# Query and key halves stored together: a part-outermost layout for q and k between projection and attention

## The diff under test

`qd` and `kd` both become `[part, b * h * d, m, token]`, with the high and low part outermost. The buffers `hi` and `lo` become one buffer `both` with four slots of (2, 512), and one store of 512 KB takes a slot out once its low half is written; a slot is freed by one store and no longer by two. In `attend` a load of q, which brought 64 partitions (both parts), becomes two loads of 32 partitions; the k loads keep their number and size.

```diff
-        hi = sb("hi", [P, SLOTS, BLK], F32R)
-        lo = sb("lo", [P, SLOTS, BLK], F32R)
+        both = sb("both", [P, SLOTS, 2, BLK], F32R)
...
-                        for part, stage, ready in ((0, hi, hi_ready), (1, lo, lo_ready)):
-                            sp.wait_ge(ready, blk * NG + n + 1)
-                            src = stage[:, n % SLOTS, :].bitcast(F32)
-                            if m % 2 == 0:
-                                dst = qd[bass.ds(b, 1), 4 * ft:4 * ft + 4, bass.ds(c, 1), part * DH:(part + 1) * DH, m // 2, :]
-                                dst = dst.rearrange("b h c d t -> (b c h) d t")
-                            else:
-                                dst = kd[bass.ds(b, 1), 4 * ft:4 * ft + 4, part * DH:(part + 1) * DH, m // 2, bass.ds(c * BLK, BLK)]
-                                dst = dst.rearrange("b h d t -> (b h) d t")
-                            sp.dma_start(dst, src).then_inc(out_slot[n % SLOTS], 16)
+                        sp.wait_ge(lo_ready, blk * NG + n + 1)
+                        dst = (qd, kd)[m % 2][:, bass.ds(b * (H * DH) + ft * P, P), m // 2, bass.ds(c * BLK, BLK)]
+                        sp.dma_start(dst.rearrange("s p t -> p s t"), both[:, n % SLOTS, :, :].bitcast(F32)).then_inc(out_slot[n % SLOTS], 16)
...
-                        act.wait_ge(out_slot[n % SLOTS], (i * (NG // SLOTS) + n // SLOTS) * 32 + 32)
-                        act.activation(hi[:, n % SLOTS, :], p_proj[n % 4][:, :], ACT.Copy,
+                        act.wait_ge(out_slot[n % SLOTS], (i * (NG // SLOTS) + n // SLOTS) * 16 + 16)
+                        act.activation(both[:, n % SLOTS, 0, :], p_proj[n % 4][:, :], ACT.Copy,
                                        scale=Q_SCALE if (n // KT) % 2 == 0 else 1.0).then_inc(hi_ready, 1)
...
-                    dve.scalar_tensor_tensor(lo[:, n % SLOTS, :], p_proj[n % 4][:, :], Q_SCALE if (n // KT) % 2 == 0 else 1.0,
-                                             hi[:, n % SLOTS, :].bitcast(F32), ALU.mult, ALU.subtract).then_inc(lo_ready, 1)
+                    dve.scalar_tensor_tensor(both[:, n % SLOTS, 1, :], p_proj[n % 4][:, :], Q_SCALE if (n // KT) % 2 == 0 else 1.0,
+                                             both[:, n % SLOTS, 0, :].bitcast(F32), ALU.mult, ALU.subtract).then_inc(lo_ready, 1)
...
                                 sp.dma_start(k[r:r + DH, bass.ds(new_head % 2, 1), :, :].bitcast(F32).rearrange("p o m t -> p (o m) t"),
-                                             kd[bass.ds(new_head, 1), part * DH:(part + 1) * DH, :, :].rearrange("o p m t -> (o p) m t"))\
-                                  .then_inc(k_in, 16)
+                                             kd[part, bass.ds(new_head * DH, DH), :, :]).then_inc(k_in, 16)
                     for dup in range(2):
-                        sp.dma_start(q[t][dup * 64:dup * 64 + 64, :, :].bitcast(F32),
-                                     qd[bass.ds(i, 1), :, :, t * P:(t + 1) * P].rearrange("o p m t -> (o p) m t")).then_inc(q_in[t], 16)
+                        for part in range(2):
+                            r = dup * 64 + part * DH
+                            sp.dma_start(q[t][r:r + DH, :, :].bitcast(F32),
+                                         qd[part, bass.ds(g * DH, DH), :, bass.ds(c * BLK + t * P, P)]).then_inc(q_in[t], 16)
...
-                    pe.wait_ge(q_in[t], i * 32 + 32)
+                    pe.wait_ge(q_in[t], i * 64 + 64)
...
-    qd = dram("qd", [B, H, BPB, 2 * DH, 2, BLK])
-    kd = dram("kd", [B, H, 2 * DH, 2, S])
+    qd = dram("qd", [2, B * H * DH, 2, S])
+    kd = dram("kd", [2, B * H * DH, 2, S])
```

More of the change, by code:

```diff
@@ L184, in _ @@
             for j in range(SLOTS):
-                sp.wait_ge(out_slot[j], NBLK * NG // SLOTS * 32 + 32)
+                sp.wait_ge(out_slot[j], NBLK * NG // SLOTS * 16 + 16)
             sp.wait_ge(v_out, NBLK * 16 + 16)
@@ L302, in _ @@
             for j in range(SLOTS):
-                act.sem_inc(out_slot[j], 32)
+                act.sem_inc(out_slot[j], 16)
             act.sem_inc(v_out, 16)
@@ L570, in _, with loads @@
         def _(sp):
-            def loads(i, new_head=None, v_head=None):
+            def loads(g, c, new_head=None, v_head=None):
+                i = g * BPB + c
                 for t in range(TPB):
@@ L602, in _ @@
             sp.dma_start(lamb[:, :], lam.broadcast_to([P, H])).then_inc(lam_in, 16)
-            loads(0, new_head=0, v_head=0)
-            for i in range(1, BPB):
-                loads(i)
+            loads(0, 0, new_head=0, v_head=0)
+            for c in range(1, BPB):
+                loads(0, c)
             with sp.Fori(1, HEADS) as g:
-                loads(g * BPB, new_head=g)
-                loads(g * BPB + 1, v_head=g)
+                loads(g, 0, new_head=g)
+                loads(g, 1, v_head=g)
                 with sp.Fori(2, BPB) as c:
-                    loads(g * BPB + c)
+                    loads(g, c)
             for n in range(PAIRS - 5, PAIRS):
@@ L1391, in build @@
     project(nc, x, (wq1, wk1, wq2, wk2, wv), wr, xe, xnt_d, qd, kd, vd, gate_d)
-    attend(nc, qd.rearrange("b h c p m t -> (b h c) p m t"), kd.rearrange("b h p m t -> (b h) p m t"),
-           vd.rearrange("b h p t d -> (b h) p t d"), lam, od.rearrange("(b c t p) (h d) -> b c t p h d", b=B, c=BPB, t=TPB, h=H))
+    attend(nc, qd, kd, vd.rearrange("b h p t d -> (b h) p t d"), lam, od.rearrange("(b c t p) (h d) -> b c t p h d", b=B, c=BPB, t=TPB, h=H))
     shared(nc, xnt_d, gate_d, wsg, wsu, wsd, acc)
```

## What the kernel has to compute

```python
xn = _layernorm(x)
q1, k1, q2, k2, v = (heads(xn @ w.T) for w in (q1_w, k1_w, q2_w, k2_w, v_w))   # 16 heads of 32
attn1 = softmax(q1 @ k1.T / sqrt(32))
attn2 = softmax(q2 @ k2.T / sqrt(32))
o = (attn1 - lam * attn2) @ v
x + o @ o_w.T + ffn(xn)        # ffn: 32 routed experts, top 4, and a shared one
```

## The kernel as it stood

| | before |
|---|---|
| time, median of 3 (us) | 5255.65 (5250.22 to 5259.54) |
| the profiled execution's own time (us) | 5261.32 |
| its span (us) | 5259.7 |
| mean granted TensorE clock | 0.967 |
| busy: PE, DVE, ACT, POOL | 94%, 70%, 65%, 52% |
| first and last q store issued in `project` (us) | 42.4 and 781.7 |
| first and last q load issued in `attend` (us) | 821.4 and 4022.9 |
| q load in `attend`: size, median from issue to landing | 64 KB, 2.3 us |

### One profiled run, no edit

The page is one execution under the profiler, slowest core; times in us unless marked ns, Lnnn a source line. Parts: engine busy times, 40 slices in busy tenths (PEclk is TensorE's granted clock), DMA queues, the critical chain, the costliest instruction groups (busy, mean ns, idle before and its releaser), DMA issues. The chain is left out here.

```text
span 5259.7 us, 117838 instructions
## 1 busy us (share of the span) xinstructions
PE 4960.7 (94%) x36176; PEld 3781.3 (72%) x36176; DVE 3657.9 (70%) x7302; ACT 3394.0 (65%) x4858; POOL 2756.0 (52%) x2779
## 2 busy tenths in 40 slices
PE   5877876999999999999999999999999999999998
PEld 4655654777777777777777777777776899998776
DVE  3322226999999999999999999999998422222115
ACT  2212215999999999999999999999998311111111
POOL 2121114778777877778777877787776000000110
PEclk8888887999999999999999999999999999998999
DMA  5433432211211211211211121121121201002977
GB/s 195 140 123 128 141 119 77 46 43 42 57 44 41 58 43 42 57 41 44 53 46 43 42 57 44 41 58 43 42 57 31 86 36 36 36 34 93 279 236 265
DMA packets 401199, 412.74 MB, mean 78 GB/s; under 512 B 105715, under 2 KB 313587, under 8 KB 395008
## 3 DMA queue, kind: packets, MB, share of 16 engines
q1 hardware_dynamic: 363776, 365.65, 24.3%
q0 software_dynamic: 16256, 21.30, 1.5%
q10 hardware_dynamic: 21120, 25.17, 1.4%
HBM read 281.50 MB, written 160.71 MB: 84 GB/s over the span
## 5 line engine op out<-in xcount | busy, mean ns | idle before, releaser
L720 ACT ACTIVATE attend_p<-attend_p,attend_nmax 128x2048 f32<-128x2048 f32 x1024 | 2057.3, 2009 | 199.8 <-DVE attend_p L754 199.8
L650 PE MATMUL attend_p_t<-attend_ident,attend_p 128*128 128x128 f32 x8192 | 1655.0, 279 | 9.1 <-ACT attend_aT L714 2.3
L628 PE MATMUL attend_p_s<-attend_k,attend_q 128*128 (+1 forms) x4096 | 1462.8, 438 | 35.8 <-DMA attend_q<-qd 33.6
L650 PEld LDWEIGHTS attend_p_t<-attend_ident,attend_p 128*128 128x128 f32 x8192 | 1061.1, 140 | 489.0 <-ACT attend_aT L714 238.2
L754 DVE TENSOR_SCALAR_CACHE_REDUCE attend_p<-attend_p_s,attend_low 128x1024 f32<-128x1024 f32 x1024 | 1303.9, 1273 | 60.8 <-PE attend_p_s L628 60.4
L754 DVE TENSOR_SCALAR_CACHE_REDUCE attend_p<-attend_p_s 128x1024 f32<-128x1024 f32 x1024 | 1243.7, 1215 | 61.0 <-PE attend_p_s L628 61.0
L653 PE MATMUL attend_p_t<-attend_ident,attend_p 128*128 128x128 f32 x4608 | 1068.5, 273 | 0.0
L714 ACT ACTIVATE attend_aT<-attend_p_t 128x512 f32<-128x512 f32 x1664 | 938.6, 589 | 68.1 <-PE attend_p_t L653 66.4
L830 POOL TENSOR_TENSOR attend_p<-attend_p,attend_coef 128x1024 f32<-128x1024 f32 x512 | 968.6, 1892 | 0.0
L829 POOL TENSOR_TENSOR attend_p<-attend_p 128x512 f32<-128x512 f32 x512 | 783.4, 1530 | 40.1
L628 PEld LDWEIGHTS attend_p_s<-attend_k,attend_q 128*128 128x128 f32 x4096 | 621.5, 192 | 95.0 <-DVE attend_p L754 58.4
(11 more groups left out here) (169 smaller groups left out, 6782.7 us busy)
## 6 DMA issues: line engine op xcount, KB each, us to landing
attend_k<-kd SPq DMA_DIRECT2D x128, 512.0 KB, 8.0
attend_q<-qd SPq DMA_DIRECT2D x1024, 64.0 KB, 2.3
experts_ewg<-in_wge SPq DMA_DIRECT2D x32, 704.0 KB, 6.1
experts_ewu<-in_wue SPq DMA_DIRECT2D x32, 704.0 KB, 7.4
qd<-project_hi SPq DMA_DIRECT2D x64, 256.0 KB
qd<-project_lo SPq DMA_DIRECT2D x64, 256.0 KB
kd<-project_hi SPq DMA_DIRECT2D x64, 256.0 KB
kd<-project_lo SPq DMA_DIRECT2D x64, 256.0 KB
```

Of the source, the lines that this page charges most:

```text
L628: last = pe.matmul(p_s[n % 2][:, c * 512:(c + 1) * 512], q[t][:, n // 2, :], k[:, bass.ds((i // BPB) % 2, 1), n // 2, at:at + 512].rearran ...
L650: last = pe.matmul(p_t[n % 2][:, c, :], p[t][0][:, at:at + P], ident[:, :], start=True, stop=added, is_transpose=True)
L720: act.activation(p[t][m][:, :], p[t][m][:, :], ACT.Exp, bias=nmax[:, t, m:m + 1], scale=-1.0, accum_out=sums[:, t, m:m + 1]).then_inc(expd, 1)
```

## Forecast, written ahead of the run

The prediction took q and k stores to bound projection before the change and TensorE after it: blocks of 69 us, 27 less, over seven and a half blocks save 203 us. Likeliest 5050 us, 5000 to 5120 us in 8 of 10.

## Measured

The edit saved 5.3% of the run time.

The changed kernel takes 4977.42 us (median, 4977.22 to 4978.77) against 5257.59 us (5250.22 to 5269.26): a ratio of 0.9466, 95% interval 0.9448 to 0.9484, or 280 us less. The forecast was 5050 us (5000 to 5120): the way was right, the gain was larger than the range allowed.

The account below looks back on a forecast made before the run.

Parts of the forecast that it names:

- The stores set the pace, on four of sixteen engines, and would move to all: Projection stage: q and k stores at 100 GB/s take 84 us of a 96 us block; new store expected on sixteen engines.
- The new store was put at about 2 us: Projection stage: a 512 KB store at the burst's rate lands in about 2 us, well before its buffer is wanted.
- All traffic of a block is some 45 us, below TensorE's own work, so TensorE bounds the new block: Projection stage: some 13 MB per block take about 45 us on the DMA engines, under TensorE's 64 us.
- TensorE's work is 64 us a block, with 5 us of block boundary 69 us, out of 96: Projection stage: TensorE's 64 us at full clock plus some 5 us of boundary make the period 69 us, 27 less.
- the eight slices of 12 us: Projection stage before the change: eight profile slices of 12 us between bursts were read as a block of 96 us.
- Seven and a half blocks' worth, 203 us: Whole projection stage: 27 us less per block over seven and a half blocks saves 203 us.
- Twice as many q loads cost nothing: Attention: q loads double in number with the same bytes, issued a turn of four tiles ahead; cost put at zero.
- Low waiting for high and one larger transfer holding a slot could cost 2 us a block: Projection stage, the case against: stores stay on four engines and a block takes 2 us more, so 5270 us; slower 0.03.

## Afterwards

### Why the direction was right and the size too small

**The cause.** The old q and k stores had four heads as the outermost dimension of their destination and ran at about 100 GB/s with a quarter of the DMA engines' time in use, while bursts with other transfers in the same stage reached 290 GB/s at 90% or more. 8.4 MB of q and k per block then set the pace of `project`: 94.6 us a block, with TensorE busy some 73 us of it and a mean granted clock of 0.86. The new stores have 128 rows outermost, and a block takes 61.7 us with TensorE busy all of it. Runs on the chip settle that the outermost count is the cause. With the new layout and two stores of 256 KB as before the kernel took 4979.23 us, against 4977.42 with the whole change. One unused row per head in that kernel, which makes the outermost count four again, brought it back to 5259.38 us. A spare row per two heads, an outermost count of two, halved the rate to 51 GB/s and gave 5896.3 us. The old layout with four stores per group, of 32 rows each, gave 4980.42 us. The two runs with a spare row are single executions, but they lie 280 and 917 us from the same kernel without it.

The Trainium skill states a rule that bears on this, in "DMA: Bandwidth & Descriptors", section "Why a DMA increments its semaphore by 16 and not by 1": a DMA uses the largest number of engines, at most 16, that divides the size of the slowest dimension other than 1 in both access patterns. By that rule the store's two sides, 128 and 4, allow four engines, 128 and 2 allow two, and 32 or 128 allow all sixteen. The trace agrees: about 100 GB/s with four outermost, 51 GB/s with two, no wait of ScalarE for a store with 128, and 22 us of such waits in the whole stage with 32. The number of engines itself is read from the share of engine time, between 20% and 30% at four and between 10% and 20% at two; the trace doesn't name the engines of a store.

**Point by point.**

- *The stores set the pace, on four of sixteen engines, and would move to all*: right. The runs above show the pace and what changes it; the number of engines rests on the share of engine time. For the kernel with two outermost, half the rate had been expected to give 5915 us, and it took 5896.3, so the pace really is the stores' rate. The new store was put at about 2 us and took a median of 2.8 to 2.9 us from issue to landing, which still held nothing up.
- *All traffic of a block is some 45 us, below TensorE's own work, so TensorE bounds the new block*: right. The DMA engines were busy 0.61 to 0.63 of a block of 61.7 us, some 38 us. TensorE was busy 60.00 of 60 us in every window from 60 to 480 us, and ScalarE's waits for stores, 331.6 us up to 560 us before, are gone.
- *TensorE's work is 64 us a block, with 5 us of block boundary 69 us, out of 96*: this step failed. A block takes 61.7 us with no gap, out of 94.6, so it saves 32.9 us and not 27, which is 41 us over seven blocks. Most of the error is the 5 us of boundary, which came from no row. Before, TensorE did wait at the boundary, 62.5 us in all between 142.5 and 805 us, for the normalised rows and for ScalarE's copies of the transposed ones; after, no such wait is left between 95.2 and 527.2 us, nor is one with the new layout and two stores. Another 2.3 us are the work itself, 61.7 and not 64; the old period, 1.4 us shorter than the eight slices of 12 us, takes that much back. The 64 us were busy time by mean granted clock, over three windows of 60 us. That reading is a little high even over whole blocks: 514.03 us at 0.86 in seven of them is 63.2 us a block.
- *Seven and a half blocks' worth, 203 us*: this failed too, by as much. The first block and the drain together were put at half a block's saving, 13.5 us. But before, the stretch from the first q store to the first v store alone took 100.1 us, more than a later block, at a clock of 0.80; after, it takes 47.5 us, less than a later block. All of a block's q and k stores lie in that stretch, while part of TensorE's work on the block was done ahead of it; so the change from the stores' pace to TensorE's gave more there, not less. Why the stores took longer there than in a later block, no run separates. The first block saved 47.3 us and the end of the stage 7.8, so 55.1 in place of 13.5. With 41 us more from the blocks and 42 more from the two ends, the 203 us of the sum become the 285.6 us that the trace shows up to the first q load of `attend`.
- *Twice as many q loads cost nothing*: right. From TensorE's first to its last score matmul, `attend` takes 3214 us with 1024 loads of 64 KB and with 2048 of 32 KB alike (833.0 to 4046.8, and 547.8 to 3762.0).
- *Low waiting for high and one larger transfer holding a slot could cost 2 us a block*: no such cost shows. ScalarE's waits for the slot are gone, and the kernel with two stores of half the size took 1.8 us more than the whole change, within the spread of its runs. Nor did the stores stay as slow as before, the other condition under which 5270 us had been named.

### What to carry to other kernels

A stretch in which the DMA share stays on a low plateau while an engine waits for transfers need not mean that there is too little to move or that the memory is slow: look at the outermost dimension of each side of the transfer, here 4 against 128, before its size or the number of issues. Both forms tried that put many rows outermost worked, a layout in which the rows join up and a few smaller stores (4977 and 4980 us here); a spare row per head is enough to lose it (5259 us). To size such a gain, put no idle time into the new period that no row shows (5 us a block here), and treat the first period and the drain as terms of their own (55.1 us here, where half a block's 13.5 had been put).

### What the runs showed of the hardware that was not expected

The issuing queue itself shows the slow stores: a store's issue on SyncE's queue had a median of 0.33 us with 128 rows outermost (two stores per group), 2.23 us with four and 4.8 us with two, at the same 256 KB.

TensorE's granted clock went with its waits: 0.84 to 0.88 on average over a block while it was idle nearly a quarter of the time, 0.64 to 0.81 in windows of the run with two outermost, and 1.00, the 2.4 GHz level, in most windows once it had no gaps. So lifting the stores paid twice: of the 32.9 us that a block saves, some 21 were idle time (94.6 less 73.4 busy, a seventh of 514.03) and some 12 clock (73.4 busy before, 61.7 after, for the same work).

The same bytes took more engine time in 128 KB stores of 32 rows: a DMA share of 0.72 at 203 GB/s, against 0.61 at 204 GB/s with 256 KB stores of 128 rows. It cost nothing here, since TensorE set the pace, and its cause wasn't tried.
